# Wide attentions: keys and queries through ScalarE's ring, the maxima spread one a place

## The chip, the cores and the metric

One Trainium2 chip, of which the kernel uses one core. The metric is the device time of one execution in microseconds (us). Before the change three runs took 6405.32 to 6424.17, with a median of 6410.35.

## What is computed

A stack of eight blocks on x of shape [8, 512, 256] in fp32: four attentions with one context (ctx_1024, same shape), each followed by a feed-forward block. Only the first two attentions matter here, both with 8 heads of 64:

```python
def _L0_xattn_ref(x, latents, ...):          # called with x=context, latents=layernorm(x)
    xn = layer_norm(x, gamma_x, beta_x)
    ln = layer_norm(latents, gamma_l, beta_l)
    q = (ln @ Wq)
    kv_x, kv_l = xn @ Wkv, ln @ Wkv
    k_x = rope_rotate_k(k_x)                 # x * cos + neg_half * sin
    k = jnp.concatenate([k_x, k_l], axis=2)
    v = jnp.concatenate([v_x, v_l], axis=2)
    attn = jax.nn.softmax(jnp.einsum('bhid,bhjd->bhij', q, k), axis=-1)
    ...
    return out @ Wo

def _L1_xattn_ref(x, context, Wq, Wk, Wv, Wo, bo):   # the same without norms, rope and own keys
    ...
    return out @ Wo + bo
```

The stages in the kernel: the prefix l0x_ marks the first attention, l1x_ the second.

## The kernel before, in words

Both wide attentions are made by `wide_attention_stage` (from L269). A batch has 4 *steps* (`WIDE_STEPS`), one for each pair of heads, so a stage has N = 32 steps. A step has KC *places*, one for each 128 keys: 8 in l0x (512 context keys and 512 of the latents' own), 4 in l1x. The order of all work is a single list, written by `wide_order` (from L177); each engine walks this list and issues its own part of every item, waiting on semaphores. So an engine's queue is in the order of the list, and an item that waits holds up all behind it on that engine.

The items. `st n,p`: TensorE makes the scores of place p of step n, for each of the two heads two accumulating products (L521, L522), high and low parts; ScalarE takes the exponential of each into PT (L632); GpSimd adds PT up over the places into SU (L416). `pv n,p`: TensorE multiplies with the values (L533), two places behind the scores. `oc`: ScalarE copies that sum out (L638). `k`, `q` (L437 in l0x, the split products of L1662 in l1x): keys and queries of a step, made two steps ahead. Each is split into a high and a low fp32r part: ScalarE writes the high parts in four copies of 64 rows (L592 keys, L608 and L609 queries), VectorE subtracts to get the low ones (items `kl` L764, `ql` L786). In l0x the context keys are rotated first: ScalarE copies swapped quarters to SW (L587), VectorE makes ROT from three operations (`kr`, L752 to L754), ScalarE makes the high parts from ROT (L600), VectorE the low ones (`kc`, L776). `mx n,f`: TensorE makes 128 queries by 512 keys of rough scores for both heads (L492), VectorE reduces them to maxima (L799 in l0x, L796 in l1x); there are F of them a step, 8 in l0x, 4 in l1x; after the last one the negated maxima are ready (in l0x by L803). `mr`: TensorE turns them to a row (L504), ScalarE writes it into QB (L619), from where it is subtracted inside the next step's scores. `sm`: TensorE sums the exponentials over the keys (L543), VectorE takes the reciprocal to R (L810, 512 columns). `at`: VectorE multiplies OS by R into AT (L815). `out`: once a batch TensorE multiplies AT by wo (L554), VectorE adds it to X (L822). `xT`, `cT`: the batch's transposed inputs (L424), taken by ScalarE and VectorE. `ln`: pieces of the next batch's norm on VectorE (15 in l0x, 6 in l1x). `v`: the values, copied by ScalarE (L613).

PSUM (eight banks) is dealt out by two rings (class `Line`): **ring A**, three banks of 512 columns, for `st` (two fills), `mr` and `v`, all emptied by ScalarE; **ring D**, two slots of two banks, for `xT`, `cT`, `k`, `q`, `mx`, `sm` and `out`, emptied mostly by VectorE, and for `k` and `q` only once VectorE has made the low parts from PSUM. The eighth bank collects `pv`. A fill waits for the emptying of the fill that had its slot before (3 fills back in A, 2 in D).

A steady step of l0x, as `wide_order` lists it (step 14; each place begins with its scores):

```
place 0  pv13,6 k16
place 1  pv13,7 oc13 kr16 kl16 mx15,3 ln5,0
place 2  pv14,0 kc16 q16 ln5,1
place 3  ql16 pv14,1 mx15,4 mx15,5
place 4  pv14,2 mx15,6 sm13 ln5,2
place 5  pv14,3 mx15,7
place 6  pv14,4 at13 mr15 mx16,0 ln5,3
place 7  pv14,5 mx16,1 mx16,2
```

And of l1x:

```
place 0  pv13,2 k16
place 1  pv13,3 oc13 kl16 mx15,2 q16 ln5,0
place 2  ql16 pv14,0 mx15,3 sm13
place 3  pv14,1 at13 mr15 mx16,0 mx16,1 ln5,1
```

The values of batch b+1 are made at places 2 and on of its predecessor's last step and at the first places of its own first step; `xT` and `cT` at step 1 of the batch before (l0x place 6, l1x place 2); `out` at the last place of the next batch's step 0.

Of the kernel before, what the change touches and what calls it, by code (L numbers as in the profile page):

```python
# [12 lines left out]
ALU = mybir.AluOpType  # L13
# [6 lines left out]
P = 128  # L20
# [6 lines left out]
HALF = 64  # L27
# [149 lines left out]
def wide_order(KC, F, rope, x_pieces, c_pieces):  # L177
# [9 lines left out]
    def produce(m):  # L187
        ks = [("k", m)], ([("kr", m)] if rope else []) + [("kl", m)], [("kc", m)] if rope else []
        return ks, [("q", m)], [("ql", m)]

# [3 lines left out]
    ahead = F // 2 - (F == 8)  # L194
    opening = norm(0) + [("xT", 0), ("cT", 0)]
    for m in range(2):
        (k, kl, kc), q, ql = produce(m)
        opening += k + kl + q + ql + kc
    opening += [("v", 0, kc) for kc in range(KC)]
    opening += [("mx", 0, f) for f in range(F)] + [("mr", 0)] + [("mx", 1, f) for f in range(ahead)]  # L200
    for n in range(N + 1):
        b, s = n // NS, n % NS
        if n < N:
            (k, kl, kc), q, ql = produce(n + 2)
            if KC == 8:
                maxima = {1: [3], 3: [4, 5], 4: [6], 5: [7]}
            else:
                maxima = {1: [2], 2: [3]}
            for p in range(KC):
                if p >= 2:  # L210
                    put(n, p, ("pv", n, p - 2))
                    if s == NS - 1 and b + 1 < B:
                        put(n, p, ("v", b + 1, p - 2))
                elif n:
                    put(n, p, ("pv", n - 1, KC - 2 + p))
                    if s == 0:
                        put(n, p, ("v", b, KC - 2 + p))
                    if p == 1:
                        put(n, p, ("oc", n - 1))
                if n + 2 < N:  # L220
                    if p == 0:
                        put(n, p, *k)
                    elif p == 1:
                        put(n, p, *kl)
                if n + 1 < N:
                    put(n, p, *[("mx", n + 1, f) for f in maxima.get(p, [])][:1])
                if n + 2 < N and KC == 4 and p == 1:
                    put(n, p, *q)
                if n + 2 < N and KC == 8 and p == 2:
# [2600 lines left out]
```

## Time and profile before

| | us |
|---|---|
| median of 3 runs | 6410.35 |
| the profiled execution | 6390.22 |
| its span | 6388.4 |
| busy TensorE (PE), of the span | 5446.6 (85%) |
| busy VectorE (DVE) | 4201.2 (66%) |
| busy ScalarE (ACT) | 2481.5 (39%) |
| busy GpSimd (POOL) | 1350.3 (21%) |
| first and last attention copy (L638), l0x | 159.9, 1387.6 |
| first and last attention copy (L638), l1x | 1661.0, 2320.7 |
| mean granted TensorE clock | 0.936 |

How to read it: the profile is one execution. PE is TensorE's products, PEld its weight loads, which lie beside them. PEclk is the share of full clock that was granted. A window's row gives its length, then each engine's busy time and (x) its instructions. In a row of the timeline or of the groups the brackets or the last column tell how long the engine was idle before it and what ended that. The whole kernel is 8 stages; the two here take about 30% of the span.

### The profile page before, as it was taken

What the parts mean: (1) busy time and instruction counts of PE and PEld (TensorE: products, weight loads), DVE (VectorE), ACT (ScalarE), POOL (GpSimd) and SP (SyncE); (2) the same over time, 40 slices, a digit from 0 to 9 for tenths busy, and PEclk for the clock granted to TensorE, in tenths of its full rate; (3) what the DMA queues carried; (4) which work ended last, traced back from release to release, by engine and by line L of the source; (5) the groups of instructions that cost most, each with busy time, mean ns of one, the idle gap of its engine ahead of it and who ended that gap; (6) DMA issues with size and microseconds to landing.
All of it is one profiled execution on the core that took longest, in us unless ns stands there. A gap on an engine that the chain in (4) does not pass through costs nothing. (4 is left out here: it accounts for less than half of the span.)

```text
span 6388.4 us, 70513 instructions
## 1 busy us (share of the span) xinstructions
PE 5446.6 (85%) x25520; PEld 3249.6 (51%) x25520; DVE 4201.2 (66%) x7564; ACT 2481.5 (39%) x4246; POOL 1350.3 (21%) x799
## 2 busy tenths in 40 slices
PE   5888888888788868886888779999699969999798
PEld 2433334433444436664677534343388843333687
DVE  5666666554666668786777755555476766666787
ACT  3455544542555531111122134445444425545222
POOL 1443344440333322221222300000000022222000
PEclk8999999999999989897999879999899979999899
DMA  1000000000000000003000042323100023332000
GB/s 50 4 4 4 4 4 4 1 5 5 20 7 7 4 14 1 1 1 119 1 1 1 20 73 40 70 47 60 45 1 1 1 47 73 73 70 37 26 1 27
DMA packets 121232, 155.02 MB, mean 24 GB/s; under 512 B 18739, under 2 KB 75509, under 8 KB 120629
## 3 DMA queue, kind: packets, MB, share of 16 engines
q1 hardware_dynamic: 120886, 150.51, 10.7%
q8 instruction: 204, 3.34, 0.2%
q14 instruction: 142, 1.16, 0.1%
HBM read 112.72 MB, written 37.75 MB: 24 GB/s over the span
## 5 line engine op out<-in xcount | busy, mean ns | idle before, releaser
L416 POOL TENSOR_TENSOR l0x_SU<-l0x_SU,l0x_PT 128x1024 f32<-128x1024 f32 x192 | 462.7, 2410 | 340.7 <-ACT l0x_PT L632 339.6
L1423 DVE TENSOR_REDUCE l2x_negm<-l2x_d 128x2 bf16<-128x1024 f32 x256 | 315.0, 1231 | 251.0 <-PE l2x_d L1178 244.3
L1423 DVE TENSOR_REDUCE l3x_negm<-l3x_d 128x2 bf16<-128x1024 f32 x256 | 311.5, 1228 | 156.1 <-PE l3x_d L1175 152.1
L632 ACT ACTIVATE l0x_PT<-l0x_a 128x512 f32<-128x512 f32 x512 | 279.8, 595 | 343.4 <-PE l0x_a L522 340.5
L799 DVE TENSOR_REDUCE l0x_mpart<-l0x_d 128x2 f32<-128x1024 f32 x256 | 305.8, 1217 | 144.9 <-PE l0x_d L492 140.9
L1291 ACT ACTIVATE l2x_PT<-l2x_a 128x512 f32<-128x512 f32 x512 | 278.0, 595 | 299.9 <-PE l2x_a L1206 299.2
L1291 ACT ACTIVATE l3x_PT<-l3x_a 128x512 f32<-128x512 f32 x512 | 278.0, 595 | 225.1 <-PE l3x_a L1206 225.0
L2650 PE MATMUL l1c_d<-l1f_XS,l1c_CT 128*128 128x256 f32 x1024 | 258.3, 403 | 59.1 <-DVEq L2157 40.6
L533 PE MATMUL l0x_o<-l0x_PT,l0x_V 128*64 128x512 f32 x1024 | 298.6, 663 | 8.3 <-ACT l0x_OS L638 8.3
L521 PE MATMUL l0x_a<-l0x_QA,l0x_KHI 128*128 128x512 f32 x512 | 243.3, 475 | 63.8 <-ACT l0x_PT L632 63.8
L2296 ACT ACTIVATE l1a_LC<-l1a_LC 128x512 f32<-128x512 f32 x134 | 84.6, 632 | 519.2 <-DVEq L2239 519.2
L2577 POOL TENSOR_TENSOR l1c_CW<-l1c_LC,l1c_r 128x2048 f32<-128x2048 f32 x33 | 151.8, 4599 | 545.3 <-DVE l1c_r L2541 545.3
L1088 POOL TENSOR_TENSOR l3x_DG<-ident_b,l3x_negm 128x256 bf16<-128x256 bf16 x256 | 157.0, 619 | 517.2 <-DVE l3x_negm L1423 278.7
L2378 PE MATMUL l1a_acc<-l1a_XN,l1a_DW 128*128 128x256 f32 x1024 | 247.7, 385 | 2.5 <-POOL l1a_DW L2314 2.5
L492 PE MATMUL l0x_d<-l0x_KHI,l0x_QA 128*128 128x512 f32 x512 | 198.5, 483 | 58.2 <-DVE l0x_QA L786 43.0
L2650 PEld LDWEIGHTS l1c_d<-l1f_XS,l1c_CT 128*128 128x128 f32 x1024 | 199.2, 202 | 93.7 <-DVEq L2157 42.5
L2314 POOL TENSOR_TENSOR l1a_DW<-l1a_LC,l1a_r 128x512 f32<-128x512 f32 x134 | 140.8, 1052 | 493.2 <-DVE l1a_r L2245 493.2
L2598 ACT COPY l1c_CT<-l1c_a 128x512 f32<-128x512 f32 x128 | 71.7, 586 | 398.1 <-PE l1c_a L2642 398.1
L1662 PE MATMUL l2f_d<-l2f_w2h,l2f_HH 128*128 128x256 f32 x768 | 217.0, 283 | 6.5 <-DVEq L1757 4.5
L1662 PE MATMUL l2f_d<-l2f_w2h,l2f_HL 128*128 128x256 f32 x768 | 215.7, 281 | 0.0
L1662 PE MATMUL l2f_d<-l2f_w2l,l2f_HH 128*128 128x256 f32 x768 | 215.6, 281 | 0.0
L2378 PEld LDWEIGHTS l1a_acc<-l1a_XN,l1a_DW 128*128 128x128 f32 x1024 | 199.8, 197 | 29.7 <-POOL l1a_DW L2314 4.2
(561 smaller groups left out, 14073.7 us busy)
## 6 DMA issues: line engine op xcount, KB each, us to landing
l1b_EW<-in_L_expert_w SPq DMA_DIRECT2D x16, 1024.0 KB, 9.3
l2x_scr<-l2x_KN SPq DMA_DIRECT2D x16, 1024.0 KB, 4.3
l3x_scr<-l3x_KN SPq DMA_DIRECT2D x16, 1024.0 KB, 4.3
l2x_KD<-l2x_scr SPq DMA_DIRECT2D x96, 128.0 KB, 6.6
l2x_QD<-l2x_scr SPq DMA_DIRECT2D x96, 128.0 KB, 9.3
l3x_KD<-l3x_scr SPq DMA_DIRECT2D x96, 128.0 KB, 5.8
l3x_QD<-l3x_scr SPq DMA_DIRECT2D x96, 128.0 KB, 8.7
X<-in_x SPq DMA_DIRECT2D x1, 4096.0 KB, 14.2
```

Of the source, the lines that this page charges most:

```text
L416: nc.gpsimd.tensor_tensor(total, so_far, PT[:, i % NPAIR, :, :], ALU.add).then_inc(s_su, 1)
L492: last = pe.matmul(Dv.slot(step)[:, e, :], QA[:, n % SLOTS, e, qc * P:(qc + 1) * P], KHI[:, n % SLOTS, e, kh * S:(kh + 1) * S], start=True ...
L521: pe.matmul(A.slot(fill)[:, :], KHI[:, n % SLOTS, e, keys], QA[:, n % SLOTS, e, :], start=True, stop=False)
L533: last = pe.matmul(bank_o[HALF * e:HALF * e + HALF, :], V[:, kc, (2 * s + e) * HD:(2 * s + e + 1) * HD], PT[:, (n * KC + kc) % NPAIR, e, : ...
L632: nc.scalar.activation(PT[:, i % NPAIR, e, :], A.slot(fill)[:, :], ACT.Exp).then_inc(A.emptied, 1)
L799: nc.vector.tensor_reduce(mpart[:, n % 2, qc, kh, :], Dv.slot(step)[:, :, :], AX.X, ALU.max)\
L1088: nc.gpsimd.tensor_tensor(DG[:, n % 2, 2 * h:2 * h + 2, qc * P:(qc + 1) * P], g.ident_b[:, :].unsqueeze(1).to_broadcast([P, 2, P]), top.un ...
L1291: nc.scalar.activation(PT[:, i % NPT, :], A.slot(("st", n, k))[:, :], ACT.Exp).then_inc(A.emptied, 1)
L1423: nc.vector.tensor_reduce(dst[:, 2 * h:2 * h + 2, 0], out[:, :, :], AX.X, ALU.max, negate=True)\
L1662: last = pe.matmul(out, a, b, start=k == 0, stop=stop and k == len(products) - 1, skip_group_check=stop)
L2378: last = pe.matmul(acc[:, i // 2, (i % 2) * D:(i % 2) * D + D], DW[:, (u * TILES + k) % RING, j * P:(j + 1) * P], XN2[:, u, t, :], start=F ...
L2650: last = pe.matmul(out[:, 0:D], CT[:, t % 2, s, :], XS[:, s, :], start=s == 0, stop=s == SC - 1)
```

## The change

It does the following.

- Keys (now two separate fills, `kl` of the latents' or, in l1x, the only keys, and `kc` of the context) and queries take banks of ring A. ScalarE first copies each whole fill to SBUF (KF for `kl`, ROT for `kc`, QF for `q`; in l0x also the four swapped quarters from PSUM) and with that empties the bank; the high parts are then copied from SBUF, and VectorE subtracts from SBUF (`kll`, `kcl`, `ql`), rotates in SBUF (`kr`).
- The maxima come one a place, over the latents' keys first. In l0x maxima 0 to 3 of step n+2 are made at places 4 to 7 of step n, and 4 to 7 at places 0 to 3 of the next step (before: 0 to 2 at places 6 and 7, and 3 to 7 at 1, 3, 3, 4, 5). The row `mr` stays at place 6. In l1x maxima 0, 1 are at places 2, 3 and then 2, 3 at 0, 1; the row at place 3.
- The sum is at place 5 (was 4), `at` at 7 (was 6) in l0x; 2 and 3 as before in l1x, with `at` behind the maximum.
- The reciprocal is written to AT and multiplied there; R is gone.
- The output product is made in two halves, at places 0 and 2 (l0x) or 0 and 1 (l1x) of step 1; `xT` and `cT` are apart, at places 4 and 6 (l0x), 1 and 2 (l1x); the norm's pieces end a place earlier.

The steady step of l0x after it, then that of l1x:

```
place 0  pv13,6 mx15,4 kl16
place 1  pv13,7 oc13 mx15,5 q16 ln5,0
place 2  pv14,0 mx15,6 kll16 kc16 ln5,1
place 3  pv14,1 mx15,7 ql16
place 4  pv14,2 kr16 mx16,0 ln5,2
place 5  pv14,3 kch16 mx16,1 sm13
place 6  pv14,4 kcl16 mr15 mx16,2 ln5,3
place 7  pv14,5 mx16,3 at13

place 0  pv13,2 mx15,2 kl16 q16
place 1  pv13,3 oc13 mx15,3 kll16 ql16 ln5,0
place 2  pv14,0 mx16,0 sm13
place 3  pv14,1 mr15 mx16,1 at13 ln5,1
```

The diff, cut to its core:

```diff
-    ahead = F // 2 - (F == 8)
+    if KC == 8:
+        ahead, maxima = 4, {0: [4], 1: [5], 2: [6], 3: [7]}
+        made = {0: ["kl"], 1: ["q"], 2: ["kll", "kc"], 3: ["ql"], 4: ["kr"], 5: ["kch"], 6: ["kcl"]}
+        first_maxima = {4: [0], 5: [1], 6: [2], 7: [3]}
+        at_sum, at_at, at_row, at_out, turns = 5, 7, 6, ((1, 0), (1, 2)), (4, 6)
+    else:
+        ahead, maxima = 2, {0: [2], 1: [3]}
+        made = {0: ["kl", "q"], 1: ["kll", "ql"]}
+        first_maxima = {2: [0], 3: [1]}
+        at_sum, at_at, at_row, at_out, turns = 2, 3, 3, ((1, 0), (1, 1)), (1, 2)
...
-        return [step] if step[0] in ("mr", "v") else []
+        return [step] if step[0] in ("mr", "v", "kc", "kl", "q") else []
...
-        return [step] if step[0] in ("xT", "cT", "k", "q", "mx", "sm", "out") else []
+        return [step] if step[0] in ("xT", "cT", "mx", "sm", "out") else []
...
+        KF, QF = sb("KF", [P, S]), sb("QF", [P, S])
-        OS, R = sb("OS", [P, S]), sb("R", [P, S])
+        OS = sb("OS", [P, S])
...
                 elif kind == "mx":
                     n, f = step[1:]
-                    qc, kh = f // KH, f % KH
+                    qc, kh = f % T, KH - 1 - f // T
                     if f == 0:
-                        if rope:
-                            pe.wait_ge(s_kh, n + 1)
-                        if KH == 2 or not rope:
-                            pe.wait_ge(s_kp, n + 1)
-                        Dv.wait_emptied(pe, ("q", n))
+                        pe.wait_ge(s_kp, n + 1)
+                        pe.wait_ge(s_ql, n + 1)
+                    if rope and f == T:
+                        pe.wait_ge(s_kh, n + 1)
...
+                elif kind == "kc":
                     n = step[1]
+                    A.wait_filled(act, step)
+                    if n:
+                        act.wait_ge(s_kc, n)
+                    nc.scalar.copy(ROT[:, :], A.slot(step)[:, :])
+                    for q in range(4):
+                        ins = nc.scalar.copy(SW[32 * q:32 * q + 32, :], A.slot(step)[32 * (q ^ 1):32 * (q ^ 1) + 32, :])
+                    ins.then_inc(A.emptied, 1)
...
+                elif kind == "kl":
+                    n = step[1]
+                    A.wait_filled(act, step)
+                    if n:
+                        act.wait_ge(s_kl, n)
+                    nc.scalar.copy(KF[:, :], A.slot(step)[:, :]).then_inc(A.emptied, 1)
+                    A.wait_emptied(act, step)
+                    for e in range(2):
+                        for r in range(2):
+                            ins = nc.scalar.copy(KHI[HALF * r:HALF * r + HALF, n % SLOTS, e, KS - S:KS],
+                                                 KF[HALF * e:HALF * e + HALF, :])
+                    ins.then_inc(s_kp, 1)
                 elif kind == "q":
                     n = step[1]
-                    Dv.wait_filled(act, step)
+                    A.wait_filled(act, step)
+                    if n:
+                        act.wait_ge(s_ql, n)
+                    nc.scalar.copy(QF[:, :], A.slot(step)[:, :]).then_inc(A.emptied, 1)
+                    A.wait_emptied(act, step)
...
-                    ch.step(nc.vector.tensor_tensor(ROT[:, :], Dv.slot(("k", n))[:, 0, :], cos[:, :], ALU.mult))
+                    ch.step(nc.vector.tensor_tensor(ROT[:, :], ROT[:, :], cos[:, :], ALU.mult))
...
-                        ins = nc.vector.tensor_tensor(QA[other, n % SLOTS, e, :], Dv.slot(("q", n))[rows, 0, :],
+                        ins = nc.vector.tensor_tensor(QA[other, n % SLOTS, e, :], QF[rows, :],
                                                       QA[rows, n % SLOTS, e, :].bitcast(F32), ALU.subtract)
...
-                    nc.vector.reciprocal(R[:, :], Dv.slot(step)[:, 0, :]).then_inc(Dv.emptied, 1)
+                    nc.vector.reciprocal(AT[:, n % NS, :], Dv.slot(step)[:, 0, :]).then_inc(Dv.emptied, 1)
```

## Rows read from the trace of the kernel before

**Rows 1.** Busy time by stretch: the stages l0x and l1x; columns in the first line.
```profile
core 0: us, PE busy (x) PEld busy (x) DVE busy (x) ACT busy (x) POOL busy (x), PEclk, DMA share, GB/s
110.00:1390.00 1280.00, 1097.88 (x3816) 506.38 (x3816) 810.48 (x1140) 646.48 (x1153) 538.16 (x224) 0.94 0.01 3
1638.00:2322.00 684.00, 586.72 (x2505) 320.35 (x2503) 442.25 (x515) 354.21 (x633) 244.65 (x103) 0.99 0.02 5
```

**Rows 2.** Busy time by stretch, l0x: six batches, the seventh, A to D, last B.
```profile
159.90:1168.86 1008.96, 861.78 (x2977) 400.24 (x2976) 646.83 (x940) 505.41 (x901) 404.17 (x168) 0.94 0.01 4
1168.86:1324.18 155.32, 138.86 (x497) 64.28 (x496) 87.88 (x86) 83.96 (x151) 67.13 (x28) 0.98 0.00 1
667.33:703.40 36.07, 30.16 (x121) 14.19 (x120) 23.82 (x25) 20.97 (x38) 16.72 (x7) 1.00 0.05 15
703.40:746.45 43.05, 33.82 (x105) 14.56 (x104) 30.29 (x54) 19.64 (x36) 16.71 (x7) 0.84 0.00 0
746.45:791.25 44.80, 43.37 (x137) 19.08 (x136) 25.51 (x34) 24.10 (x44) 17.26 (x8) 0.96 0.00 1
791.25:834.29 43.04, 35.39 (x137) 18.48 (x137) 27.50 (x46) 19.45 (x36) 16.81 (x7) 1.00 0.00 1
1204.95:1238.80 33.85, 29.85 (x105) 12.79 (x104) 21.50 (x21) 19.42 (x37) 16.76 (x7) 0.95 0.00 1
```

**Rows 3.** Busy time by stretch, l1x: one steady step (B), then seven batches.
```profile
1682.73:1700.90 18.17, 15.28 (x64) 7.44 (x64) 14.88 (x26) 10.42 (x20) 7.12 (x3) 1.00 0.01 1
1661.04:2285.19 624.15, 537.00 (x2296) 297.43 (x2296) 402.44 (x464) 321.74 (x575) 214.00 (x91) 0.99 0.02 6
```

**Rows 4.** Waits of TensorE in l0x and l1x: us in total, times, longest.
```profile
PE l0x_a L521 <- ACT l0x_PT L632: 63.8, 30, 3.6
PE l0x_d L492 <- DVE l0x_QA L786: 43.0, 23, 5.8
PE l0x_a L504 <- DVE l0x_negm L803: 42.2, 17, 4.3
...
PE l1x_d L1662 <- DVE l1x_KLO L764: 31.6, 23, 2.5
PE l1x_d L543 <- DVE l1x_QA L786: 18.5, 15, 1.3
```

**Rows 5.** Timeline of one B, TensorE, ScalarE, VectorE: start, us, instruction, idle before.
```profile
703.08 0.50 PE L521 MATMUL l0x_a<-l0x_QA,l0x_KHI 128*128 128x512 f32 x1 [2.38 <-ACT l0x_PT L632]
713.39 0.85 PE L492 MATMUL l0x_d<-l0x_KHI,l0x_QA 128*128 128x512 f32 x2 [2.29 <-DVE l0x_QA L786]
...
720.35 1.08 PE L533 MATMUL l0x_o<-l0x_PT,l0x_V 128*64 128x512 f32 x4
...
722.94 1.08 PE L533 MATMUL l0x_o<-l0x_PT,l0x_V 128*64 128x512 f32 x4
728.32 0.60 PE L504 MATMUL l0x_a<-ident_b,l0x_negm 128*1 128x128 bf16 x8 [4.30 <-DVE l0x_negm L803]
...
736.99 1.98 PE L437 MATMUL l0x_d<-l0x_CT,l0x_wk 128*128 128x512 f32 x4
738.81 1.88 PE L437 MATMUL l0x_d<-l0x_XT,l0x_wk 128*128 128x512 f32 x4
...
697.68 2.35 ACT L587 COPY l0x_SW<-l0x_d 32x512 f32<-32x512 f32 x4 [4.02 <-PE l0x_d L437]
...
707.20 3.48 DVE L776 TENSOR_TENSOR l0x_KLO<-l0x_ROT,l0x_KHI 64x512 fp32r<-64x512 f32 x2
...
719.46 3.35 DVE L810 RECIPROCAL l0x_R<-l0x_d 128x512 f32<-128x512 f32 x1
...
723.78 2.33 DVE L63 TENSOR_TENSOR l0x_t<-l0x_t,l0x_mv 128x4 f32<-128x4 f32 x1
```

**Rows 6.** Groups by line, l0x: instructions | busy us, mean ns | idle before.
```profile
L600 ACT CAST l0x_KHI<-l0x_ROT 64x512 fp32r<-64x512 f32 x120 | 74.0, 617 | 1.6
...
L776 DVE TENSOR_TENSOR l0x_KLO<-l0x_ROT,l0x_KHI 64x512 fp32r<-64x512 f32 x60 | 53.6, 893 | 25.7 <-ACT l0x_KHI L600 24.2
...
L764 DVE TENSOR_TENSOR l0x_KLO<-l0x_d,l0x_KHI 64x512 fp32r<-64x512 f32 x60 | 41.3, 688 | 11.3 <-ACT l0x_KHI L592 10.2
```

More of the change, by code:

```diff
@@ new lines, in wide_order @@
+        for p in range(KC):
+            if p >= 2:
+                put(n, p, ("pv", n, p - 2))
+                if s == NS - 1 and b + 1 < B:
+                    put(n, p, ("v", b + 1, p - 2))
+            elif n:
+                put(n, p, ("pv", n - 1, KC - 2 + p))
+                if s == 0:
+                    put(n, p, ("v", b, KC - 2 + p))
+                if p == 1:
+                    put(n, p, ("oc", n - 1))
+            if n + 1 < N:
+                put(n, p, *[("mx", n + 1, f) for f in maxima.get(p, [])])
+            if n + 2 < N:
+                put(n, p, *[(kind, n + 2) for kind in made.get(p, [])])
+            if n + 1 < N and p == at_row:
+                put(n, p, ("mr", n + 1))
+            if n + 2 < N:
+                put(n, p, *[("mx", n + 2, f) for f in first_maxima.get(p, [])])
+            if n and p == at_sum:
+                put(n, p, ("sm", n - 1))
+            if n and p == at_at:
+                put(n, p, ("at", n - 1))
@@ new lines, in wide_order @@
+        if n and s == 0:
+            for i, (step, p) in enumerate(at_out):
+                put(n + step, p, ("out", b - 1, i))
+        if s == 0 and b + 1 < B:
+            first = NS * b - NS // 2 if b else 0
+            end = (NS * b + 1) * KC + turns[0]
+            items = norm(b + 1)
+            for i, item in enumerate(items):
+                put(0, first * KC + 1 + i * (end - first * KC - 1) // len(items), item)
+            put(NS * b + 1, turns[0], ("xT", b + 1))
+            put(NS * b + 1, turns[1], ("cT", b + 1))
@@ L259, in wide_order @@
+    for kc in (KC - 2, KC - 1):
+        put(N, 0, ("pv", N - 1, kc))
+    put(N, 0, ("oc", N - 1), ("sm", N - 1), ("at", N - 1), ("out", B - 1, 0), ("out", B - 1, 1))
     steps = opening
@@ L546, in _ @@
                 elif kind == "out":
-                    b = step[1]
+                    b, i = step[1:]
                     if b == 0:
@@ L551, in _ @@
                     Dv.wait_room(pe, step)
-                    for t in range(T):
+                    for t in range(2 * i, 2 * i + 2):
                         for c in range(OC):
-                            last = pe.matmul(Dv.slot(step)[:, t // 2, t % 2 * D:t % 2 * D + D], AT[:, c, t * P:(t + 1) * P],
+                            last = pe.matmul(Dv.slot(step)[:, 0, t % 2 * D:t % 2 * D + D], AT[:, c, t * P:(t + 1) * P],
                                              wo[:, c, :], start=c == 0, stop=c == OC - 1)
```

161 lines of the change are left out of this document (34 added, 127 removed).

## The prediction

> **What bounds the kernel now.** First I read the busy time of the two stages that the change touches. In the 8-place stage (l0x, 32 steps) TensorE is busy 1097.9 of 1280 us, in the 4-place stage (l1x) 586.7 of 684; VectorE, the next, has 810.5 and 442.3 [rows 1]. So TensorE is the bound, with 182 and 97 us of waiting. The question is which waits go, and what is late next.
>
> Second, one window per step, cut where ScalarE starts its copy of the attention sum (place 1) [rows 2]. In l0x they repeat in fours, a batch: A has the transposes, B only steady work, C all eight value products, D the output product. B lasts 43.05 us with TensorE granted 0.84 of its clock and VectorE busy 30.3. In the last batch, which prepares no norm, the same B lasts 33.85 with VectorE busy 21.5: 9.2 us hang on VectorE being late, though it isn't full. TensorE's work at full clock is 30.2 (A), some 28.9 (B: 29.85 at clock 0.95), 41.6 (C: 43.37 less its 4%) and 35.4 (D), together 136.1; six batches last 1009.0, or 168.2 each. In l1x seven batches last 624.2 with TensorE busy 537.0 [rows 3]: 89.2 a batch, 76.7 of it work.
>
> Third, the waits [rows 4]. In l0x: 63.8 us for an exponential that frees a bank of ring A, 43.0 for the query split ahead of a step's first maximum, 42.2 for the negated maxima ahead of their row: 149 of the 182. In l1x: 31.6 (the queries wait for a slot of ring D that the key split holds) and 18.5 (the sum waits for one that the query split holds).
>
> Fourth, one B in order of time [rows 5]. TensorE stands 2.38 us since ScalarE has eight copies of a key fill (from 697.68, four in 2.35) ahead of its exponentials; 2.29 us for the query split, behind VectorE's 3.48 us pair; 4.30 us for the last maximum, behind a 3.35 us reciprocal and a norm operation of 2.33. After these pauses the granted clock is below full: it has a level of 2.4 GHz and one of 1.2, and 0.84 is a mixture. 33.8 us busy against 28.9 is 5 us of it.
>
> **The change, part by part, l0x.** A place costs TensorE 2.6 us (scores, product, maximum: 720.35 to 722.94), a key or query fill 1.8 (736.99 to 738.81) [rows 5].
>
> *The row three places behind its last maximum.* Maximum 7 moves from place 5 to 3; the row stays at 6, so it gets two more places and the sum, over 6 us. VectorE's lateness here is 4.3. The 42.2 us go.
>
> *Queries at place 1, first used at place 4.* Before they were made at 2 and used at 3. The hand count below has the query copies done 12.5 us into the step; VectorE then does maximum 7 and the split, 17.4 to 18.8, and TensorE comes to that maximum at 18.7. Of 43.0 / 28 = 1.5 us a step I leave 0.2.
>
> *Keys and queries out of ring D.* It then turns on maxima, sum, output and transposes alone, so no slot waits for a split. The last two waits of [rows 4] have that cause.
>
> *Into ring A.* Its three banks take three fills more a step, and ScalarE three 128x512 copies of about 0.6, in all 22 us of its 40: room, but its queue is in order, and behind each copy stand four more, then the exponentials. In places 0, 1 and 2 TensorE needs 2.6 + 1.8 = 4.4, together 13.2. ScalarE needs 1.1 for exponentials, 0.6, and four copies at 0.617 [rows 6] or 2.35 for the swap: 4.2, 4.8 with the attention copy, 4.1, so 13.1, and it starts one fill behind. A fill needs the bank of three fills back. Followed place by place: scores at place 3 wait 0.5, those at place 4, behind the context keys' bank, 0.9. That is 1.4 us a step against 2.4 now. The rotation now reads SBUF, so ring A isn't held through it. Its four copies, at place 5, meet the sum there, with TensorE at 3.6 and ScalarE at 3.6: no wait.
>
> *VectorE.* Five operations a step (one of the rotation, two of the keys, two of the queries) read SBUF in place of ring D. A key split takes 0.688 from PSUM and 0.893 from SBUF on average [rows 6]: +0.2 each, 1.0 in all. Halving the output's addition and writing the reciprocal to the output buffer cost nothing, the latter as that buffer's last reader is four steps old; if the output product were a whole step late, the reciprocal would wait for it.
>
> *The output in halves*, at places 0 and 2 of the following step: half of D's surplus over B, 3.3 us of TensorE, moves from D to A. The first half needs the batch's last product, which VectorE makes after the maximum of place 7, some 2.3 us after it; the scores, a third of a place, cover 0.9. I put 1.4 of wait into A.
>
> Sum per batch: A 30.2 + 3.3 + 1.4 for this wait and 1.1 for ScalarE's = 36.0. B is VectorE's: 30.3 + 1.0, and 0.05 us between each of 54 instructions: 34.0. C 41.6 + 1.6 = 43.2. D 35.4 - 3.3 + 1.4 = 33.5. Together 146.7, so six batches gain 1009.0 - 880.2 = 128.8. The seventh, 155.3 [rows 2], becomes 35.5 + 31 + 43.2 + 33.5 = 143.2: 12.1. The last steps make no keys: 0. In the opening ScalarE's copies are in series: six more of 0.6 and waits between, +5. l0x: 136.
>
> **l1x.** Keys and queries are both made at place 0, so ScalarE has 3.1 + 3.0 us of copies in one piece. Followed place by place for B: the exponentials of place 1 end 11.5 us into the step, and the scores of place 2 wait 2.5 for one of them, the product behind them 0.6 for the attention copy: 3.1 us against the 2.9 that are lost now (18.17 less 15.28 [rows 3]). With value products or output between, ScalarE catches up: 2.2 and 2.8, and 2.5 where the output's input is late. 10.6 a batch against 12.5; seven times 1.9 is 13, less 2.5 in the opening: 11.
>
> Sum: 136 + 11 = 147. The profiled execution took 6390.2, so 6243; the median of the runs is 20 us above it: **6263**. Best end: no wait and full clock in both stages, 6 x 32.1 + 19.2 + 87.2 = 299, so 6111. Bad end: the waits that I left in l0x doubled (10.6 a batch, 74) and nothing in l1x: 62 gained, 6348.
>
> **Rivals.**
> 1. *VectorE behind GpSimd.* A four-element product of two SBUF sources takes 2.33 us, and a pair that should take 1.4 takes 3.48 [rows 5], both while GpSimd adds. If its additions (16.7 us of each step) catch the three moved groups as often as they run, that is 3 x 0.45 x 2.1 = 2.8 us a step. B becomes 36 and the others 1 longer, so l0x gains 104; in l1x the query split is 1 us later each step, -28. Time 6323. Against it: the key split from SBUF averages 0.893, so about one in ten is caught.
> The Trainium skill, "SBUF — State Buffer", section "Who interferes with whom", has a tensor_tensor with both inputs in SBUF contend with GpSimd's reads, the later one standing until the first has finished. The 2.33 us row agrees; with every group caught, its sum would be this rival's or worse.
> 2. *ScalarE's ring becomes the wait, and it is slower.* Today one block of eight copies costs 2.38. After the change there are three blocks and the rotated keys' in l0x, a double block in l1x. At 2.4 each l0x loses 9.6 a step against 8.0 now (32.1 / 4), l1x 5.0 against 3.1: 28 steps x 3.5 = 98, so 6508. It decides where a block keeps the bank of three fills back longer than TensorE's 4.4 us place; my count has the two equal. Against it: VectorE's waits go whatever ScalarE does, and each block has half of today's copies.
> 3. *It does not bite.* VectorE is a place late in B, the first maximum still waits for the query split, the order changes and the time doesn't: 6405. Against it: the B without norms.
> 4. *All of it hidden.* 0.5 us a step left and full clock: 1009 - 6 x 138.1 = 180, 19 and 73: 6138.
>
> **Numbers.** Forecast 0.57, rival 1 0.18, rival 2 0.08, rival 3 0.05, rival 4 0.12. The range, 6160 to 6360, takes in the forecast with its bad end and rival 1; it leaves out rivals 2 and 3 and half of 4. About 0.3% (19 us) can be told from no change. Faster 0.87, same 0.04, slower 0.09.
>
> **What would show it.** Right: B windows near 34 us at a clock over 0.95; no wait of the row for the negated maxima; scores waiting for exponentials some 1.4 us a step, at places 3 and 4; l1x's B near 18.2 with a wait of 2.5 us at place 2. Wrong: B over 38 with VectorE idle (ScalarE's ring), SBUF-to-SBUF splits near 1.3 us on average (rival 1), or the first maximum waiting for the split over 1 us a step.

## The result and the profile after

The changed kernel took 6510.05 us (median, 6502.74 to 6525.57) against 6417.26 (6405.32 to 6438.52) of the kernel before in the same session: a ratio of 1.0152, 95% interval 1.0127 to 1.0177. It is 93 us slower; 154 faster was forecast. The profiled execution has a span of 6523.8 us, 135 more than the one before: 99 of them lie in the two stages below, 38 behind l1x in code that is the same, so these 38 say nothing of the change.

First view, busy time by stretch, from the first to the last copy of an attention sum of each stage (31 step lengths; first line l0x, second l1x; columns as in [rows 1]). The kernel before:

```profile
159.90:1387.57 1227.67, 1062.15 (x3710) 490.15 (x3708) 770.56 (x1050) 621.93 (x1110) 519.60 (x217) 0.95 0.01 3
1661.04:2320.65 659.61, 568.75 (x2432) 310.80 (x2432) 425.07 (x478) 338.80 (x606) 235.32 (x100) 0.99 0.02 5
```

The kernel after, with the four steps of one batch of l0x, C, D, A, B, behind:

```profile
153.22:1390.27 1237.05, 1065.98 (x3709) 502.14 (x3707) 911.96 (x1067) 681.00 (x1200) 532.80 (x217) 0.93 0.01 3
1668.93:2418.11 749.18, 611.57 (x2412) 319.88 (x2412) 469.03 (x485) 374.92 (x658) 245.46 (x99) 0.91 0.02 5
562.85:605.65 42.80, 40.43 (x135) 17.95 (x134) 26.48 (x33) 25.96 (x48) 17.32 (x8) 1.00 0.00 1
605.65:652.69 47.04, 36.91 (x125) 18.04 (x124) 35.42 (x47) 21.62 (x39) 16.81 (x7) 0.89 0.00 1
652.69:694.41 41.72, 35.49 (x138) 18.57 (x137) 30.63 (x27) 23.06 (x41) 17.55 (x7) 0.92 0.04 13
694.41:730.10 35.69, 30.73 (x106) 13.59 (x105) 34.00 (x53) 21.50 (x40) 17.40 (x7) 0.90 0.00 1
```

l0x gained nothing (1227.7 before, 1237.1 after), and l1x lost 90. A batch of l0x has 167.2 us, about as before (168.2 on average, [rows 2]), in other parts: B fell from 43.05 to 35.7 and C from 44.8 to 42.8, but A rose from 36.1 to 41.7 and D from 43.0 to 47.0. TensorE has the same work. VectorE doesn't: it is busy 912.0 us in l0x where it had 770.6, though of its work only the output's addition changed, into two pieces.

Second view, TensorE's waits, l0x and then l1x (us in total, times, longest; [rows 4] are those of before):

```profile
PE l0x_d L471 <- issue: 87.7, 29, 5.0
PE l0x_d L533 <- DVE l0x_AT L791: 32.1, 7, 5.0
PE l0x_d L522 <- DVE l0x_mpart L775: 30.9, 7, 4.4
PE l0x_a L500 <- ACT l0x_SW L567: 10.0, 23, 0.4
PE l0x_a L459 <- ACT l0x_SW L567: 7.7, 7, 1.1
...
PE l0x_a L500 <- ACT l0x_PT L622: 1.6, 2, 0.9
```

```profile
PE l1x_d L471 <- issue: 60.3, 15, 5.2
PE l1x_a L500 <- ACT l1x_PT L622: 40.3, 23, 2.2
PE l1x_a L500 <- ACT l1x_QB L609: 21.4, 31, 1.3
```

The wait for the exponentials (63.8) is down to 1.6 and the row's (42.2) is gone, as forecast. In their place stand 87.7 us ahead of the maxima ("issue": the profile shows no releaser), 32.1 ahead of the output and 30.9 ahead of the sum; in l1x 60.3, 40.3 and 21.4 are new.

Third view, groups of VectorE in l0x; [rows 6] have 893 and 688 ns for the two key splits, and the query split was 688:

```profile
L762 DVE TENSOR_TENSOR l0x_QA<-l0x_QF,l0x_QA 64x512 fp32r<-64x512 f32 x60 | 117.7, 1961 | 2.0
...
L752 DVE TENSOR_TENSOR l0x_KLO<-l0x_KF,l0x_KHI 64x512 fp32r<-64x512 f32 x60 | 82.0, 1366 | 1.0
L752 DVE TENSOR_TENSOR l0x_KLO<-l0x_ROT,l0x_KHI 64x512 fp32r<-64x512 f32 x60 | 65.0, 1083 | 2.5 <-DVE l0x_CT L733 1.2
L741 DVE TENSOR_TENSOR l0x_SW<-l0x_SW,l0x_sin 128x512 f32<-128x512 f32 x30 | 35.6, 1186 | 0.0
```

Fourth view, the timeline of a D step around the largest of these waits, VectorE, GpSimd, TensorE (start, us, instruction, idle before):

```profile
783.13 5.32 DVE L762 TENSOR_TENSOR l0x_QA<-l0x_QF,l0x_QA 64x512 fp32r<-64x512 f32 x2
...
800.18 3.45 DVE L752 TENSOR_TENSOR l0x_KLO<-l0x_ROT,l0x_KHI 64x512 fp32r<-64x512 f32 x2
...
806.26 0.68 DVE L791 TENSOR_TENSOR l0x_AT<-l0x_OS,l0x_AT 128x512 f32<-128x512 f32 x1
```

```profile
782.80 5.10 POOL L398 TENSOR_TENSOR l0x_SU<-l0x_SU,l0x_PT 128x1024 f32<-128x1024 f32 x2 [1.71 <-ACT l0x_PT L622]
```

```profile
782.95 1.08 PE L512 MATMUL l0x_o<-l0x_PT,l0x_V 128*64 128x512 f32 x4
788.55 1.19 PE L471 MATMUL l0x_d<-l0x_KHI,l0x_QA 128*128 128x512 f32 x2 [4.52 <-issue]
...
791.38 1.98 PE L512 MATMUL l0x_o<-l0x_PT,l0x_V 128*64 128x512 f32 x4
...
807.00 1.54 PE L533 MATMUL l0x_d<-l0x_wo,l0x_AT 128*128 128x256 f32 x3 [5.00 <-DVE l0x_AT L791]
```

The two halves of the query split run from 783.13 to 788.45 beside two additions of GpSimd in a row, 782.80 to 787.90; alone two such halves take 1.4. TensorE stands 4.52 us from 784.03 and goes on at 788.55, 0.1 behind the split: that is the "issue" of the waits. Every such wait of over 1 us ends 0.1 us behind a query split. Behind the stall the four products take 1.98 us where they took 1.08: the granted clock is 1.00 from 770 to 784 and 0.50, the lower level of 1.2 GHz, from 788.6 to 793. The four steps of a batch differ: the two halves take 5.28 us together in this one and 3.41, 3.42 and 4.03 in the others, and again so in the next batches. At the end of the step VectorE has the context keys' split (3.45), two maxima and the multiplication into AT, done at 806.94, and the output product stands 5.00 us for it.

### The profile page after: what moved, and what is told of

Its sections match the earlier page's. It is cut to its first block and busy times, and to the rows that moved or that the text cites. A ratio compares the mean times of both kernels' runs of the same rounds, so it can differ in the third digit from the quotient of the medians.

```text
span 6523.8 us, 70775 instructions
## 1 busy us (share of the span) xinstructions
PE 5500.2 (84%) x25327; PEld 3281.3 (50%) x25520; DVE 4392.2 (67%) x7580; ACT 2590.0 (40%) x4406; POOL 1374.8 (21%) x799
## 5 line engine op out<-in xcount | busy, mean ns | idle before, releaser
L471 PE MATMUL l0x_d<-l0x_KHI,l0x_QA 128*128 128x512 f32 x512 | 212.6, 499 | 102.4 <-issue 87.7
L772 DVE TENSOR_REDUCE l1x_negm<-l1x_d 128x2 bf16<-128x1024 f32 x128 | 155.7, 1219 | 184.8 <-PE l1x_d L471 184.1
L471 PEld LDWEIGHTS l0x_d<-l0x_KHI,l0x_QA 128*128 128x128 f32 x512 | 86.4, 203 | 283.2 <-issue 239.8
L622 ACT ACTIVATE l1x_PT<-l1x_a 128x512 f32<-128x512 f32 x256 | 140.5, 601 | 202.4 <-PE l1x_a L501 201.5
```

The source lines that it names most:

```text
L471: last = pe.matmul(Dv.slot(step)[:, e, :], QA[:, n % SLOTS, e, qc * P:(qc + 1) * P], KHI[:, n % SLOTS, e, kh * S:(kh + 1) * S], start=True ...
L622: nc.scalar.activation(PT[:, i % NPAIR, e, :], A.slot(fill)[:, :], ACT.Exp).then_inc(A.emptied, 1)
```

## The experiments

Four causes can make this picture: GpSimd's additions (rival 1), the order of splits and maxima, the place of the output, and ScalarE's double block in l1x. The runs take them apart. Ratios are to the kernel before, with 95% intervals. That kernel took 6417.3 us in the session of the result and 6403.9 to 6413.3 in the sessions of the runs, so of two times from different sessions the ratios give the better difference.

**1 and 2. Without GpSimd's additions, after and before.** Both kernels keep every addition but make it 8 of 512 columns wide; SU is set to 1 at the start, so the sums of the exponentials lack most of their columns.

```diff
-                    nc.gpsimd.tensor_tensor(total, so_far, PT[:, i % NPAIR, :, :], ALU.add).then_inc(s_su, 1)
+                    nc.gpsimd.tensor_tensor(total[:, :, 0:8], so_far[:, :, 0:8], PT[:, i % NPAIR, :, 0:8], ALU.add).then_inc(s_su, 1)
```

> The changed kernel with GpSimd's additions of the exponentials cut to 8 of 512 columns per head (so the sums are wrong, all semaphores stay), in both wide stages. Theory 1 (VectorE behind GpSimd): query and key splits go back to 0.69 us each from 1.96 and 1.37, TensorE's wait of 3 to 5 us ahead of a step's first maximum goes, the time falls by 120 to 180 us to about 6350 and below the kernel before. Theory 2 (ScalarE's queue and ring A): VectorE gets quicker but the time stays above 6460, and the difference to b_noadd stays near +90. Theory 3 (the first maximum now comes one place behind the query split whatever the split costs): the wait shrinks but about 1.5 us a step of it stays, time about 6430.

> The kernel before with the same cut of GpSimd's additions, as the partner of a_noadd. Theory 1: it gains less than the changed kernel does, as fewer of its vector operations have both sources in SBUF: 10 to 60 us, about 6370. Theories 2 and 3: the same 10 to 60 us; what tells them apart from theory 1 is whether a_noadd is then below or above this one.

After: 6272.2 us, 0.9776 (0.9747 to 0.9806). Before: 6313.7, 0.9852 (0.9821 to 0.9883). The additions cost the kernel before 100 us and the changed one 238, and without them the change gains 42. The changed kernel without them, stages and then A to D:

```profile
143.14:1204.11 1060.97, 1008.09 (x3711) 477.38 (x3711) 691.24 (x1064) 678.70 (x1201) 70.16 (x217) 0.99 0.01 4
1484.35:2171.83 687.48, 591.74 (x2412) 313.07 (x2412) 398.94 (x485) 374.50 (x657) 44.77 (x98) 0.95 0.02 5
427.64:461.97 34.33, 33.24 (x138) 17.35 (x137) 23.04 (x27) 22.95 (x42) 2.25 (x7) 1.00 0.05 16
461.97:490.84 28.87, 27.98 (x106) 12.44 (x105) 24.98 (x53) 21.39 (x39) 2.38 (x7) 1.00 0.00 1
490.84:532.15 41.31, 40.21 (x135) 18.02 (x134) 21.66 (x33) 25.96 (x47) 2.22 (x8) 1.00 0.00 1
532.15:571.31 39.16, 34.40 (x125) 16.96 (x123) 26.13 (x47) 21.52 (x40) 2.49 (x6) 0.96 0.00 1
```

```profile
L763 DVE TENSOR_TENSOR l0x_QA<-l0x_QF,l0x_QA 64x512 fp32r<-64x512 f32 x60 | 41.3, 688 | 2.0
```

A batch has 34.3 + 28.9 + 41.3 + 39.2 = 143.7 us; the clock is 0.99, and the query split is back at 0.69. VectorE's busy time is 691 us, where the kernel before without additions has 689: what raised 770.6 to 912.0 is GpSimd alone, and what its additions cost VectorE in l0x went from 82 us to 221.

TensorE pays in two ways: in l0x it waits longer, and its products, the same in both, are busy 1066.0 us with the additions and 1008.1 without, at clocks of 0.93 and 0.99. That is 58 of the 176 us between the two.

The Trainium skill, "SBUF — State Buffer", section "Who interferes with whom", says that a VectorE instruction with two inputs in SBUF contends with a GpSimd instruction that reads SBUF, and one with at most one, outside VectorE's faster two-port modes, does not; these runs agree, with 0.69 against 1.96 us for the query split. So does the kernel before, whose query split reads one operand from PSUM: 23 of its 60 halves begin while an addition runs, and they take 0.69 too. l1x takes 687.5 without the additions (before: 657.3), so 59 of its 90 us are GpSimd's too and 30 are not.

**3. The price of reading SBUF in the old order.** The kernel before, with ScalarE copying each key and query fill to SBUF first and the splits reading that; order, rings and places stay.

```diff
+                        nc.scalar.copy(KF[:, :], Dv.slot(step)[:, KH - 1, :])
...
+                    nc.scalar.copy(QF[:, :], Dv.slot(step)[:, 0, :])
...
-                            ins = nc.vector.tensor_tensor(KLO[rows, n % SLOTS, e, KS - S:KS], Dv.slot(("k", n))[rows, KH - 1, :],
+                            ins = nc.vector.tensor_tensor(KLO[rows, n % SLOTS, e, KS - S:KS], KF[rows, :],
...
-                        ins = nc.vector.tensor_tensor(QA[other, n % SLOTS, e, :], Dv.slot(("q", n))[rows, 0, :],
+                        ins = nc.vector.tensor_tensor(QA[other, n % SLOTS, e, :], QF[rows, :],
```

> The kernel before, its order and rings untouched, with one part of the change: ScalarE also copies each key and query fill to SBUF and VectorE's splits subtract from that copy, while the slot is given back at the same point as before. Theory 1: the splits rise from 0.69 to 1.1 us or more on average and the time by 30 us or more. Theory 2 (ScalarE): the splits stay near 0.75, the time rises by what 0.6 us of copy adds ahead of each block, about 20 us. If neither counts: within 10 us of before.

6497.6 us, 1.0121 (1.0089 to 1.0154). The loss is there, but not by the cause that was expected:

```profile
L789 DVE TENSOR_TENSOR l0x_QA<-l0x_QF,l0x_QA 64x512 fp32r<-64x512 f32 x60 | 44.1, 735 | 67.1 <-ACT l0x_QB L612 66.0
L767 DVE TENSOR_TENSOR l0x_KLO<-l0x_KF,l0x_KHI 64x512 fp32r<-64x512 f32 x60 | 41.2, 686 | 25.7 <-ACT l0x_KHI L594 24.6
```

```profile
559.43 1.41 DVE L789 TENSOR_TENSOR l0x_QA<-l0x_QF,l0x_QA 64x512 fp32r<-64x512 f32 x2 [0.50 <-ACT l0x_QB L612]
```

```profile
560.51 2.58 POOL L417 TENSOR_TENSOR l0x_SU<-l0x_SU,l0x_PT 128x1024 f32<-128x1024 f32 x1 [3.34 <-ACT l0x_PT L635]
```

(Groups as above, then the timeline of a B.) The splits kept 0.69 and 0.74 us. What grew is ScalarE's block ahead of the slot's return (exponentials 63.8 to 78.1, l1x's key slot 31.6 to 50.3): 33 us of waits, where l0x is 37 us longer and l1x 41. The rest fits TensorE's products, busy 26 and 23 us longer at a lower clock (0.93 and 0.96, before 0.95 and 0.99).

So an operand in SBUF isn't enough for the long split. It must also begin while an addition runs. Of the 60 halves of the query split here 11 do: seven with 0.11 us or less of the addition left take 0.69, three with 0.43 left take 0.98, one with 2.17 left takes 2.72. In 29 more an addition begins during the half, and they keep 0.69. In the old order the split comes right behind ScalarE's copies, when the exponentials, and so the additions, have stood behind the same copies: the pair at 559.43 takes 1.41 in a pause of GpSimd of 3.34 us that ends at 560.51. The change puts the split a place or two behind the copies, where the additions have resumed. In the changed kernel 43 of the 60 halves of the query split begin while one runs and take 1.31 to 2.74 us, and the 17 others take 0.69. Of the key split's 60 halves 23 are long in the same way.

**4. The order alone.** The kernel before with the changed order of l0x's maxima, row, sum and AT; keys and queries stay in ring D, and the output is one piece at place 7.

```diff
-    ahead = F // 2 - (F == 8)
+    ahead = F // 2
...
+                    if p < 4 and n + 1 < N:
...
+                        put(n, p, ("mx", n + 1, 4 + p))
...
+                    if p == 6 and n + 1 < N:
+                        put(n, p, ("mr", n + 1))
+                    if p >= 4 and n + 2 < N:
+                        put(n, p, ("mx", n + 2, p - 4))
+                    if n and p == 5:
+                        put(n, p, ("sm", n - 1))
+                    if n and p == 7:
+                        put(n, p, ("at", n - 1))
```

> The kernel before with the other part alone, in the 8-place stage only: one maximum a place, four of them made two steps ahead at places 4 to 7, the row at place 6, sum at 5, product at 7; keys and queries stay in ring D, made at places 0 and 2, splits read PSUM; output in one piece. Theories 1 and 2: the 42 us wait of the row goes and nothing of the changed kernel's cost comes, so 40 to 120 us faster than before. Theory 3: the first maximum, one place behind the split, waits 1.5 us a step or more, so no gain or a small loss; a key fill that holds a slot of ring D beside the maxima could add waits of 1 to 2 us a step.

6399.1 us, 0.9988 (0.9972 to 1.0004). The row's wait is gone and B has 37 to 40 us, but D rose from 43.0 to 49.8: the output right behind the multiplication at place 7 waits 21.7 us (8 times), the sum 26.8. The context keys' split, which reads SBUF in the kernel before already, rose from 0.89 to 1.40. Nothing is left of the gain.

**5 to 8. Query first, output later, l1x put back, and all three.** In one session.

```diff
-        made = {0: ["kl"], 1: ["q"], 2: ["kll", "kc"], 3: ["ql"], 4: ["kr"], 5: ["kch"], 6: ["kcl"]}
+        made = {0: ["q"], 1: ["kl"], 2: ["ql", "kc"], 3: ["kll"], 4: ["kr"], 5: ["kch"], 6: ["kcl"]}
```

> The changed kernel with the query made at place 0 and the split key at place 1 of l0x's steps, and their splits at 2 and 3 (the change has the key first): the query split then lies two places ahead of the first maximum that reads it, not one; nothing else moves. Theory (the split that became a content wait): the 87.7 us in which TensorE stands ahead of the first maxima in l0x fall to under 20, and the time from 6510 to about 6440. Rival (VectorE, slowed by GpSimd, is as busy as the stage allows and the wait only turns up elsewhere): 6490 to 6510, with the waits for the score split, the maxima's slots or the exponentials up by as much.

```diff
-        at_sum, at_at, at_row, at_out, turns = 5, 7, 6, ((1, 0), (1, 2)), (4, 6)
+        at_sum, at_at, at_row, at_out, turns = 5, 7, 6, ((1, 2), (1, 3)), (4, 6)
...
-        at_sum, at_at, at_row, at_out, turns = 2, 3, 3, ((1, 0), (1, 1)), (1, 2)
+        at_sum, at_at, at_row, at_out, turns = 2, 3, 3, ((1, 1), (1, 1)), (1, 2)
```

> The changed kernel with the two halves of the output at places 2 and 3 of the second step of the next batch in l0x (the change: 0 and 2), and both at place 1 in l1x. Theory (the multiplication for AT at place 7 with the output right behind it is a wait of its own): the 32.1 us (7 of 5.0) ahead of the output in l0x fall to under 7 and the time to about 6485. Rival (the wait is only where TensorE's lead over VectorE is given up, and another takes its place): 6505 to 6515.

The l1x stage is made by the functions of the kernel before, under other names:

```diff
-        wide_attention_stage(nc, g, "l1x_"
+        wide_attention_stage_b(nc, g, "l1x_"
```

> l0x as after the change, l1x as before it. Theory (the l1x stage loses by itself, through ScalarE's block of copies at place 0 and what the clock does behind those waits): l1x takes 660 us again between its first and last attention copy (after: 749), l0x stays near 1237, the time is 6415 to 6425: all that the change lost is l1x's, and l0x gave nothing. Rival (the profiled l1x stage was an outlier, its true loss some 30 us): 6475.

> l0x as after the change but with query first (as in the first of these runs) and the output's halves at places 2 and 3 (as in the second); l1x as before the change. If the three losses are separate and each is mended: 6510 less 70, less 25, less 90 = 6325, faster than both kernels. If VectorE's lengthened operations bound l0x whatever the order: 6400 to 6420, no faster than before.

Query first: 6513.4, 1.0171 (1.0146 to 1.0196), no faster than after (1.0152), and l0x takes 1263.7 where after took 1237.1. The theory fell and the rival stands. The maxima's wait for the split is gone and the sum's has grown, 30.9 to 164.2:

```profile
PE l0x_d L522 <- DVE l0x_mpart L775: 164.2, 29, 8.2
```

```profile
L752 DVE TENSOR_TENSOR l0x_KLO<-l0x_KF,l0x_KHI 64x512 fp32r<-64x512 f32 x60 | 120.3, 2005 | 1.0
...
L762 DVE TENSOR_TENSOR l0x_QA<-l0x_QF,l0x_QA 64x512 fp32r<-64x512 f32 x60 | 83.1, 1386 | 2.0
```

And the two splits have changed prices with their places: at place 3 the key split now takes 2.0 us (the query split had 1.96 there), at place 2 the query split 1.39 (the key split had 1.37). The price belongs to the place in the step, by what GpSimd does then. The 87.7 us did end with the query split each time, but that was only the point where TensorE met a VectorE that was behind.

Output later: 6427.8, 1.0037 (1.0021 to 1.0053), 82 us less than after (74 by the ratios), where 25 were expected. l0x gives 69 of them (1168.3) and l1x 4.

```profile
468.05:508.30 40.25, 37.78 (x154) 21.18 (x152) 27.28 (x28) 23.05 (x41) 16.96 (x7) 0.96 0.06 14
...
586.53:625.09 38.56, 31.41 (x109) 13.83 (x108) 34.53 (x46) 21.62 (x39) 16.82 (x7) 0.91 0.00 0
```

D fell from 47.0 to 38.6, A from 41.7 to 40.3. Besides the 5.0 us ahead of the output the 4.4 ahead of the sum left: the output held a slot of ring D while it waited, and the maxima and the sum stood behind it. I had read one wait of a pair.

l1x put back: 6401.7, 0.9994 (0.9981 to 1.0006), 108 less than after (101 by the ratios); l1x takes 657.2, l0x 1237.6 as after. All of the net loss is l1x's.

All three: 6391.2, 0.9980 (0.9967 to 0.9993), not the 6325 of the sum. With query first l0x takes 1227.5, where with the output moved and the key first it took 1168.3.

**9 and 10. Two of the three repairs, and first maxima a place later.** The key stays first: l0x as changed, with the output at places 2 and 3, and l1x as before. The second has l0x's first maxima at places 5 to 7 besides:

```diff
-        ahead, maxima = 4, {0: [4], 1: [5], 2: [6], 3: [7]}
+        ahead, maxima = 3, {0: [3], 1: [4], 2: [5], 3: [6, 7]}
...
-        first_maxima = {4: [0], 5: [1], 6: [2], 7: [3]}
+        first_maxima = {5: [0], 6: [1], 7: [2]}
```

> l0x as after the change, but with the output's halves at places 2 and 3; l1x as before the change. The output moved alone gave 6427.8 (80 less than after), l1x put back alone 6401.7 (106 less). If the two losses are separate they add: about 6325, faster than the kernel before by 1.2%. Rival (they share one cause, the clock's level after the stalls, so that the second gives little): 6390 to 6400.

> The kernel above with l0x's first maxima one place later (at places 5, 6, 7 of the step before and 0 to 2 of their own, the last two at 3). Theory (the 93 us ahead of the first maxima are only where TensorE meets VectorE, which bounds these steps by its lengthened operations; with the query made first they moved to the row sum): within 15 us of the kernel above, the wait falling here and growing at the sum or the row. Rival (the place between split and first maximum is the cause): 50 us or more faster than the kernel above.

6338.3 us, 0.9889 (0.9867 to 0.9911): faster than both kernels, and the two repairs nearly add (82 and 108, together 172; by the ratios 74, 101 and 169). A place later: 6337.3, 0.9896 (0.9868 to 0.9923), the same, with the wait ahead of the first maxima down from 93.6 to 53.6 and the one for their slots up from 20.2 to about 41, though the place between split and maximum was there. As with query first, TensorE only meets VectorE elsewhere.

**11. l1x with key and query at two places.**

```diff
-        made = {0: ["kl", "q"], 1: ["kll", "ql"]}
-        first_maxima = {2: [0], 3: [1]}
+        made = {0: ["kl"], 1: ["kll", "q"], 2: ["ql"]}
+        first_maxima = {3: [0, 1]}
```

> The changed kernel with l1x's query made at place 1 (its split at 2) and both first maxima at place 3, where the change makes key and query together at place 0: ScalarE's 1.2 + 4.8 us of copies for the two are split over two places. Theory (the block holds the exponentials and the maxima): the 40.3 us ahead of the scores for PT in l1x fall to under 15, those for QB too, l1x takes 700 us or less where after took 749, and the time is about 6460. Rival (the cause is that the maxima are one a place and two steps ahead, or VectorE's lengthened splits): l1x above 735, 6495 to 6515.

6454.6 us, 1.0074 (1.0048 to 1.0100), 55 less than after; l1x takes 713.3.

```profile
PE l1x_d L471 <- DVE l1x_AT L786: 58.6, 28, 2.5
PE l1x_d L471 <- issue: 27.0, 7, 4.2
PE l1x_d L471 <- DVE l1x_QA L762: 23.6, 7, 3.4
```

The scores' waits for PT and QB fell from 61.7 us to 9.5, so ScalarE's block did cause them. But 713 is above the 700 expected: the maxima at place 3 now wait 109 us, 58.6 of them behind the reciprocal, where they waited 60. Splitting the block gave back 36 of the 90 us. C, with the value products, shows it best: 22.0 us before, 25.2 after with the additions or without them, 22.1 here. What remains wasn't taken apart; VectorE's splits are longer here than after, 1.49 and 1.31 us against 0.91 and 1.13.

**12. Two of seven additions cut.** The changed kernel with the additions of places 2 and 3 in l0x at 8 columns, so that the sums lack two of the eight key tiles.

```diff
+                    w = 8 if KC == 8 and kc in (2, 3) else S
-                    nc.gpsimd.tensor_tensor(total, so_far, PT[:, i % NPAIR, :, :], ALU.add).then_inc(s_su, 1)
+                    nc.gpsimd.tensor_tensor(total[:, :, 0:w], so_far[:, :, 0:w], PT[:, i % NPAIR, :, 0:w], ALU.add).then_inc(s_su, 1)
```

> The changed kernel without most of GpSimd's additions of places 2 and 3 in l0x (8 columns of 512 are added, so the row sums lack two pairs of key tiles); the additions of the five other places and all of l1x's stay. Theory (a split takes long because an addition lies in the same place of the step): the query split falls from 1961 ns to under 800, the wait ahead of the first maxima from 88 us to under 20, and the time to 6430 or less; the splits and rotary products of other places keep their length. Rival (all of VectorE's operations are slowed by GpSimd's share of time, about two sevenths less here): the query split at 1600, the time 6470 to 6500.

6463.5 us, 1.0079 (1.0052 to 1.0106); 47 gained, not the 80.

```profile
L763 DVE TENSOR_TENSOR l0x_QA<-l0x_QF,l0x_QA 64x512 fp32r<-64x512 f32 x60 | 58.5, 975 | 2.0
L741 DVE TENSOR_TENSOR l0x_ROT<-l0x_ROT,l0x_cos 128x512 f32<-128x512 f32 x30 | 46.1, 1535 | 2.0 <-DVE l0x_XT L734 1.2
L742 DVE TENSOR_TENSOR l0x_SW<-l0x_SW,l0x_sin 128x512 f32<-128x512 f32 x30 | 42.1, 1403 | 0.0
L753 DVE TENSOR_TENSOR l0x_KLO<-l0x_KF,l0x_KHI 64x512 fp32r<-64x512 f32 x60 | 40.9, 682 | 1.0
```

```profile
PE l0x_d L523 <- DVE l0x_mpart L776: 96.5, 21, 5.8
```

The splits of those places fell to 0.68 and 0.98, and the wait ahead of the maxima from 88 to 15 us. But I had expected the other places' operations to keep their length, and they did not: the rotation's two products rose from 0.98 and 1.19 to 1.54 and 1.40. In the changed kernel's timeline above they are short while GpSimd stands still behind the long split, from 787.90 to 792.16: both products begin at 789.89 or later and take 0.69 each. As soon as that stall goes, the next group meets an addition, and the wait moves as in run 5: the sum's rises from 30.9 to 96.5 us.

**13. The order and the output's place with the fills in ring D.** Run 4 with the output at place 3 of the second step.

```diff
-                    if n and s == 0 and p == KC - 1:
-                        put(n, p, ("out", b - 1))
+                    if n > 1 and s == 1 and p == 3 and b:
+                        put(n, p, ("out", b - 1))
```

> The kernel before with the changed order of l0x's maxima, row, sum and AT (as in the earlier run with the order alone, 6399.1) and the output, in one piece, at place 3 of the second step; keys and queries stay in VectorE's ring and the splits read PSUM. Theory (the order is what gains, and the output right behind AT is what took it back): the fourth steps of l0x fall from 49.8 to about 41, the time to 6335 to 6350, as the kernel with the fills in ScalarE's ring (6338). Rival (two slots of VectorE's ring for keys, queries and the maxima are too few: the 33 us ahead of the maxima for the query's slot stay or grow): 6375 to 6400.

6391.8 us, 0.9975 (0.9962 to 0.9988): the theory fell.

```profile
PE l0x_a L552 <- ACT l0x_PT L663: 63.6, 30, 3.6
PE l0x_d L585 <- DVE l0x_QA L817: 31.3, 7, 5.0
```

D fell to 38.8, but A rose from 36.0 to 48.1: in ring D the output waits 31.3 us for a slot that a query split holds. The 63.6 us of the exponentials stay as well. So the order and the output's place gain little with the fills in ring D, and 55 us in l0x with ring A (run 9). Ring A with the old order wasn't run.

**14. The mended kernel without additions.** Run 9 with the edit of run 1.

> The mended kernel (changed l0x with the output at places 2 and 3, l1x as before) with GpSimd's additions cut to 8 of 512 columns, so that the row sums are incomplete. Theory (GpSimd's additions are what lengthens VectorE's splits, and with the output moved nothing else stands ahead of TensorE in l0x): a query split of 690 ns, under 20 us ahead of the first maxima, l0x's batches at about 138 us, 6205 to 6220. Rival (the order itself leaves stalls that the additions only hid): 6250 or more.

6186.1 us, 0.9651 (0.9628 to 0.9674), 152 below the mended kernel and some 20 under the expectation.

```profile
144.57:1179.05 1034.48, 995.35 (x3711) 473.25 (x3711) 690.92 (x1064) 679.42 (x1200) 70.47 (x217) 1.00 0.01 4
416.57:454.31 37.74, 36.28 (x154) 20.51 (x152) 23.75 (x28) 23.04 (x41) 2.36 (x7) 1.00 0.05 15
454.31:483.21 28.90, 28.03 (x106) 12.44 (x105) 24.98 (x53) 21.40 (x40) 2.38 (x7) 1.00 0.00 0
483.21:524.51 41.30, 40.20 (x135) 18.03 (x134) 21.64 (x33) 25.96 (x47) 2.23 (x8) 1.00 0.00 1
524.51:555.97 31.46, 29.26 (x109) 12.98 (x108) 25.36 (x46) 21.51 (x40) 2.49 (x6) 1.00 0.00 1
```

A batch has 37.7 + 28.9 + 41.3 + 31.5 = 139.4 us at full clock, against 143.7 with the output at its old place.

## Why the prediction was wrong, by its own steps

**VectorE's price for SBUF (the step that failed most).** It was taken as +0.2 a split, 1.0 us a step, from the 0.893 of [rows 6], an average over one group at one place. Measured: (912.0 - 770.6) / 31 = 4.6 us a step. Rival 1 had the mechanism, but put "how often" by GpSimd's share of time, 0.45, and 2.1 us for a pair, so 0.95 us a split; the query split grew by 2.5 a step and the key split by 1.4. The additions aren't spread at random: both engines follow TensorE's places, so a group at a place with an addition meets it in the same steps of every batch. Both halves of a pair can meet one (5.32 in place of 1.4). Rival 1 also let only 5 of its 11 us a batch become time. Measured, the additions make VectorE's operations 28.5 us longer a batch ((912.0 - 691.2) / 31, times 4) and the batch 23.5 longer (167.2 against 143.7). So its sum, 6323, was too mild by 187 us.

**l0x, without that.** The forecast had 146.7 us a batch; runs 1 and 14 have 143.7 and 139.4. In run 1 B, to be 34.0, is 28.9; C, to be 43.2, is 41.3; D, to be 33.5, is 39.2; A, to be 36.0, is 34.3. The two central claims hold: the row's 42.2 us are gone, and so are the exponentials' 63.8; of the 1.4 us a step that ScalarE's ring was to cost, the trace has (10.0 + 7.7 + 1.6) / 32 = 0.6. With the additions B was 35.7 and C 42.8, near the forecast; D and A were not.

**The output (mis-sized, and one part left out).** 1.4 us of wait were put into A. It is 5.0 a batch (2.3 without the additions: 16.4 us, 7 times, in run 1), in D's window, since the split of the context keys and two maxima stand ahead of the multiplication on VectorE. The 4.4 us of the sum behind the slot that it holds were not seen. Run 6: 74 to 82 us for the output's move in the whole kernel.

**The query split (misread).** "Before they were made at 2 and used at 3" was wrong. Before, the first maximum of the step that reads the queries came at place 6, three places behind the split; the 43.0 us of [rows 4] were the wait for the slot of ring D that the query fill held. After, the first maximum is one place behind the split and waits for its content. But run 5 shows that the single place between them is not what costs: with two places the time was no better and the sum waited instead.

**l1x (wrong sign).** 11 us were to be gained and 90 were lost: 59 by the additions (with them the query split averages 0.91 and the key split 1.13 us), some 30 not. ScalarE's block was forecast at 2.5 us a step at place 2. The longest such wait is 2.2, and run 11 removed 52 us of waits by splitting the block and gained 36 us in the stage. The term expected ScalarE to catch up beside the value products, but C rose by 3.2 us for the block alone. It also left out that VectorE was late.

**The clock.** The forecast let the waits' end bring it back to over 0.95 in B. Runs 1 and 14, with few waits, have 0.99 and 1.00 in l0x; after has 0.93 (0.90 in B), with TensorE's work in B at 30.7 us instead of 28.0. So the stalls are paid for a second time: in l0x 58 of the 176 us that the additions cost are longer products.

**The rivals and the signs.** Rival 2's sum, 6508, lies 2 us from the measured 6510 by luck: it had ScalarE's ring lose 1.6 us a step more than now in l0x, and there the ring's waits fell from 63.8 to 19.3 us in all; only l1x shows its block. Rival 3, the order changing and the time not, describes l0x's 1227.7 and 1237.1, but the cause that it names, a VectorE late by a place, came from the additions. Two of the signs of being wrong that the prediction named came: splits from SBUF at 1.37 and 1.96 us (named: 1.3), and 87.7 / 29 = 3.0 us of wait a step ahead of the first maximum (named: 1).

**What stays open.** Query first makes run 8 53 us slower than run 9. VectorE is busy 932.0 us in l0x there and 883.8 in run 9, mostly in the rotation (cosine product 1.60 against 0.69 us, sine product 1.11 against 0.69), as in run 12 when the long split's stall was shortened. That this is the whole of it wasn't tested.

## What to carry to other kernels

An average duration of a VectorE operation says nothing of what it costs at another place of a periodic schedule: look at the timeline for what GpSimd does at the new place, and before giving an operand up from PSUM to SBUF count the operation at the length that it has when it begins behind a running addition. A wait that a trace shows on one engine may be only the point where it meets a slower one; to test that, move the consumer one place and see whether the time or only the wait's name changes. A product that is queued right behind its own last input holds its PSUM slot while it waits, so it stalls what comes behind as well. Two places of distance were worth 63 us here with the rest of l0x's change in place (6401.7 to 6338.3), though only 7 with the fills in ring D (6399.1 to 6391.8).

## What the runs showed of the hardware that was not expected

Two 64x512 subtractions of VectorE from SBUF took 5.32 us beside two 128x1024 additions of GpSimd in a row, and 1.4 alone. The additions ended at 785.15 and 787.90, the halves at 785.70 and 788.45, each 0.55 us later. The same 0.55 stands behind the halves of run 3: 0.43 us of an addition left gave 0.98, 2.17 left gave 2.72. A half that had begun before the addition kept 0.69, 14 times in the changed kernel and 29 in run 3. GpSimd pays little: the additions of l0x that began within such a split took 2.65 us on average, the others 2.38.
